# Routing weights of four experts broadcast from SBUF partitions, not from a DRAM copy

### What is the reference?

```python
scores = softmax(xt @ gate_w.T)
top_vals, top_idx = top_k(scores, 2)
combine = sum(one_hot(top_idx, 8) * top_vals[..., None], axis=1)      # tokens x 8
for e in range(8):
    h = silu(xt @ W1[e] + B1[e]) * (xt @ W3[e] + B3[e])
    y += combine[:, e:e+1] * (h @ W2[e] + B2[e])
y += shared_expert(xt)
out = layernorm(x + y)
```

### What was edited?

SyncE no longer stores the eight rows to `weights_dram` and no longer waits for that store. Each broadcast reads its row from the one SBUF partition that holds it (68 to 71 of `sz_a`). On ScalarE `copy_rows` stands ahead of the silu of expert 3 instead of behind it.

```diff
@@ sync
             sp.wait_ge(rows_copied, 1)
-            sp.dma_start(weights_dram, weight_rows).then_inc(rows_stored, 16)
-            sp.wait_ge(rows_stored, 16)
             for n in range(NE - NSPREAD):
-                row = weights_dram[NSPREAD + n:NSPREAD + n + 1]
-                sp.dma_start(broad[n], row.broadcast_to([P, T])).then_inc(weights_broad[n], 16)
+                row = weight_rows[NSPREAD + n:NSPREAD + n + 1]
+                sp.dma_start(broad[n], row.unsqueeze(1).broadcast_to([1, P, T])).then_inc(weights_broad[n], 16)
@@ scalar
             expert_silu(2)
+            copy_rows()
             expert_silu(3)
-            copy_rows()
             copy_weights()
             expert_silu(4)
```

### What did one profiled run look like?

The page is one execution under the profiler, slowest core; times in us unless marked ns, Lnnn a source line. Parts: engine busy times, 40 slices in busy tenths (PEclk is TensorE's granted clock), DMA queues, the critical chain, the costliest instruction groups (busy, mean ns, idle before and its releaser), DMA issues.

```text
span 52.3 us, 917 instructions; the slowest of 8 cores (51.5 to 52.3 us)
## 1 busy us (share of the span) xinstructions
PE 47.8 (91%) x294; PEld 38.6 (74%) x294; DVE 37.3 (71%) x87; ACT 35.7 (68%) x62; POOL 28.4 (54%) x47
## 2 busy tenths in 40 slices
PE   4999989999999999999599999999999999999800
PEld 4998544424469888989399978788888998989600
DVE  0000199999959799968678899777798899966710
ACT  4500667899579999977669766927898479492520
POOL 5988976059500059799900029998998059400000
PEclk9999999999999999999999999999999999999999
DMA  0699899897100000000000000002679410000033
GB/s 0 159 291 229 178 250 266 292 258 273 61 0 0 0 13 0 0 0 6 0 6 0 0 0 0 6 6 55 99 191 257 175 44 0 0 0 0 0 107 93
DMA packets 2581, 4.34 MB, mean 83 GB/s; under 512 B 264, under 2 KB 1288, under 8 KB 2576
## 3 DMA queue, kind: packets, MB, share of 16 engines
q1 hardware_dynamic: 2576, 4.28, 30.2%
HBM read 4.00 MB, written 0.28 MB: 82 GB/s over the span
## 4 chain that ended last, share of the span: by engine, by line
PE 85%; DVE 4%; ACT 4%; issue 2%; ACTq 0%; DVEq 0%
PE psD L265 7%; PE psD L304 6%; PE psZ L258 5%; PE psX L273 4%; PE psX L258 4%; PE psX L259 4%; PE psX L260 4%; PE psZ L260 3%; PE psZ L259 3%; PE psD L258 3%; PE psD L259 3%; PE psD L260 3%; PE psX L386 3%; PE psZ L273 3%; PE psD L309 3%; PE psX L357 2%
## 5 line engine op out<-in xcount | busy, mean ns | idle before, releaser
L738 DVE SCALAR_TENSOR_TENSOR conv<-psX,lead,conv 128x256 f32<-128x256 f32 (+1 forms) x6 | 3.3, 571 | 6.4 <-ACT conv L558 6.3
L265 PE MATMUL psD<-const-float32-0.0 128*128 128x128 f32 x24 | 5.0, 377 | 0.8 <-PEq L1201 0.8
L265 PEld LDWEIGHTS psD<-const-float32-0.0 128*128 128x128 f32 x24 | 4.5, 284 | 0.7 <-issue 0.7
L558 ACT ACTIVATE conv<-psX,lead 128x256 f32<-128x256 f32 (+1 forms) x3 | 1.9, 631 | 3.6 <-PE psX L273 3.6
L1128 POOL TENSOR_TENSOR h_l<-conv,h_h 128x512 fp32r<-128x512 f32 x3 | 3.9, 1307 | 0.3 <-ACT h_h L672 0.2
L1128 POOL TENSOR_TENSOR h_l<-term,h_h 128x512 fp32r<-128x512 f32 x2 | 2.6, 1328 | 2.1 <-ACT h_h L672 2.1
L1117 POOL TENSOR_TENSOR w_l<-w_raw,w_h 128x768 fp32r<-128x768 f32 x2 | 3.6, 1798 | 0.0
L1077 POOL TENSOR_TENSOR decayed_z_c<-ae,sz_c 128x256 f32<-128x256 f32 x1 | 0.7, 735 | 4.6 <-ACT ae L587 4.6
L1104 POOL TENSOR_TENSOR w_l<-w_raw,w_h 128x384 fp32r<-128x384 f32 x3 | 3.1, 1019 | 0.2
L273 PE MATMUL psX<-lead 128*128 128x258 f32 x8 | 3.0, 504 | 0.2 <-DVE conv L738 0.2
L304 PE MATMUL psD<-xconv,wdt_sb 128*128 128x512 f32 x6 | 3.1, 627 | 0.0
(11 more groups left out here) (245 smaller groups left out, 169.8 us busy)
## 6 DMA issues: line engine op xcount, KB each, us to landing
w_raw<-w_dram SPq DMA_DIRECT2D x3, 384.0 KB, 9.6
w_turned<-w_dram SPq DMA_DIRECT2D x1, 576.0 KB, 9.0
ae<-weights_dram SPq DMA_DIRECT2D x2, 256.0 KB, 5.9
xconv<-weights_dram SPq DMA_DIRECT2D x2, 256.0 KB, 7.0
lead<-lead_dram SPq DMA_DIRECT2D x1, 352.0 KB, 3.5
lead<-lead_dram SPq DMA_DIRECT2D x1, 289.0 KB, 3.5
out_dram<-o_tm SPq DMA_DIRECT2D x2, 128.0 KB, 2.0
wdt_sb<-w_dt_dram SPq DMA_DIRECT2D x1, 224.0 KB, 5.2
```

Source lines behind the costliest of these rows:

```text
L265: pe.matmul(dst[:, 0:P], nothing, nothing, start=True, stop=True)
L738: dve.scalar_tensor_tensor(out=to, in0=ps, scalar=const(u, w), in1=to, op0=ALU.mult, op1=ALU.add).then_inc(convolved, 1)
```

### How fast was the old version?

| | |
|---|---|
| time, median of 3 runs | 54.22 us (53.83 to 58.28) |
| time of the profiled execution | 54.14 us |
| its span, slowest core (the 8: 51.5 to 52.3) | 52.3 us |
| granted TensorE clock | 0.983 to 1.000 of full speed |
| PE busy | 47.8 us (91%) |
| DVE busy | 37.3 us (71%) |
| ACT busy | 35.7 us (68%) |
| POOL busy | 28.4 us (54%) |
| chain that ended last | PE 85%, DVE 4%, ACT 4% |
| DMA | 4.34 MB; HBM read 4.00 MB, written 0.28 MB |

### Did it help?

The edit cost 58.0% of the run time.

| | before | after |
|---|---|---|
| time, median (of 6 runs each) | 54.22 us | 85.45 us (85.15 to 87.54) |
| ratio to before, 95% interval | | 1.5804 (1.5726 to 1.5882) |
| time of the profiled execution | 54.14 us | 85.15 us |
| its span, slowest core | 52.3 us | 83.4 us (the 8: 82.4 to 83.4) |
| mean granted TensorE clock, by core | 0.983 to 1.000 | 0.778 to 0.808 |

The medians are over all executions; the ratio and its interval leave out those that ran slow on one or both dies (58.28 and 58.66 us before, 87.54 us after).

The account below looks back on a forecast made before the run. Broadcasts from neighbouring SBUF partitions at 22 to 25 GB/s were to bound the kernel: last row at 76 to 81 us, plus 7.7 us behind it and 1.9 us from span to time, gives 85 to 90; predicted 85 us, range 54 to 89.

Parts of the forecast that it names:

- These neighbours together hand out about what one DMA engine carries: At the source of the four broadcasts: the neighbouring SBUF partitions together give 22 GB/s or somewhat more.
- The rate: Four broadcasts from SBUF: 1.05 MB take 42 to 47 us at 22 to 25 GB/s, last row at 76 to 81.
- the slow end of that sum: Upper end of the forecast time, from the slowest broadcast rate of 22 GB/s: 90 us.
- The part behind the last row: From taking up the last broadcast row to the span's end: 7.7 us, as in the kernel before.
- the fast end: Lower end of the summed 85 to 90 us, taken as the prediction: 85 us.
- Issued 1.9 us earlier: Broadcast issue without the store and its wait: at about 32.8 instead of 34.70, some 1.9 us earlier.
- only the 0.25 us wait lies on the path: VectorE's wait for a broadcast at 41.93: of the earlier issue, only this 0.25 us can be gained.
- gives back about as much: ScalarE's silu 3, now behind the 0.59 us copy, delays gate 3 and loses about the 0.25 us gained.
- The way to the other side: Broadcasts: one-partition reads run as fast as DRAM's, rows land 1.9 us earlier, 54.1 us; within 2% given 23%.

### Why was the prediction right, and where its terms missed?

**The main cause.** All 128 packets of a row, and all four rows, are read from SBUF partitions 68 to 71, and these partitions together give 27.4 GB/s. With that source the kernel takes 85.45 us and not 54.22. With four transfers of the same size read from all 128 partitions of SBUF it took 54.41 us at 330 GB/s. With four source partitions and four DMA engines it took 89.18 us (24.6 GB/s) when the partitions were 68 to 71 and 57.62 us (97 GB/s) when they were 64, 68, 72 and 76. So the limit goes with the neighbouring partitions, with 16 engines as with four. The access pattern of the change, used on the DRAM source, cost nothing (54.44 us).

**"These neighbours together hand out about what one DMA engine carries."** That the four neighbours share one limit was right (24.6 GB/s against 97 GB/s with partitions apart), and it is the step that decided. That this limit is about one engine's rate was the author's estimate; no row of the kernel before showed a read from one partition. The runs put the two rates side by side: the neighbours gave 27.4 GB/s to 16 engines and 24.6 to four, and one busy engine moved 24.3 GB/s (97 by four with partitions apart) or 23.8 (380 GB/s by 16 from 34 to 36 us, read from all 128 partitions). That the one sets the other was not shown. The 260 GB/s of 39 to 41 us before were not those of two broadcasts: of the four, all issued by 36.5, the first landed at 39.8 and the second at 41.9. Two terms of the sum were mis-sized, in opposite directions:

- The rate. The prediction took 22 to 25 GB/s, from the 22 GB/s of one busy engine in the earlier trace rows and somewhat more, and a last row at 76 to 81 us. Measured were 27.4 GB/s for the last three rows and 26.4 over all four, and the last row was taken up at 73.22 us. The first bytes came at 33.5 us, as forecast, so the 3 to 8 us too many are the rate's. (At 22 GB/s four rows take 47.7 us, so the slow end of that sum was 91 us and not 90, and the range ended below it, at 89.)
- The part behind the last row. The prediction carried over 7.7 us from the kernel before. It took 10.2 us: TensorE had stood idle while it waited, and the granted clock was 0.50 to the end and not 1.00. TensorE's work for expert 7 and the layer norm took 6.0 us and not 3.5. That step of the sum failed: the lower clock was not in it, and the term missed 2.5 us.

The forecast of 85 us at the fast end met 85.45 us partly because these two errors have opposite signs. With the last row at its measured time and the clock left at full the sum would have been 73.2 + 7.7 + 1.9 = 82.8 us.

**Issued 1.9 us earlier, of which "only the 0.25 us wait lies on the path".** The first broadcast was issued 2.2 us earlier (32.48 against 34.70). That early rows are worth almost nothing was right and stronger than said: the wait of 0.25 us stood on one core of eight only, and with the tiles all landed by 37 us the kernel still took 54.41 us, where the same order on ScalarE with the rows from DRAM took 54.33 us.

**Silu 3 behind the copy "gives back about as much".** Mis-sized: with the copy moved ahead of silu 3, and nothing else changed, the kernel was 0.24 to 0.58 us slower (54.33 against 54.04 us). The trace shows the cost at one place: TensorE spreads the first weights 0.42 us later, because it must wait for the gate of expert 3, which waits for the silu of expert 3. The price was on every core and the wait that was won back on one. The way to the other side, 54.1 us, would therefore have been about 54.4 us, which is what the kernel with the changed order and a fast source measured.

### What carries over to other kernels?

Price a DMA by where its bytes come from as well as by where they go: broadcasts that read one SBUF partition 128 times ran here at 27.4 GB/s (partitions 68 to 71) and at 26 GB/s (partition 64, from 36 to 40 us), a twelfth of the 330 GB/s that the same number of bytes reached from all partitions. The detour through DRAM, which costs one store and 1.6 us before the first issue, was much the cheaper way: 54.22 against 85.45 us. Before a transfer is moved earlier, look at whether anything waits for it: here the whole wait was 0.25 us, on one core of eight.

### What did the runs show of the hardware?

- The busy DMA share did not tell the bytes: 16 engines at a share of 0.90 moved 27 GB/s when the rows came from single neighbouring partitions, and 330 GB/s at 0.89 when they came from all 128. Here a share near full with a tenth of the usual GB/s went with one crowded source.
- The issues of DMAs were themselves held. Two issues on the SyncE queue that took 0.4 us each before took 6.8 and 9.7 us behind the slow rows, and the 6.8 us stood in the chain that ended last. They were not what limited the rows: with four source partitions side by side the two issues took 3.4 and 3.6 us, and the rows came at 24.6 GB/s.
- The number of DMA engines at work differed with the access pattern: a source of four partitions, each repeated 32 times (4 x 32 x 512), ran on a share of 0.25 to 0.26, which reads as four engines of 16, and the source of one partition repeated 128 times (1 x 128 x 512) on 0.90, for the same 128 packets of 2 KB.
- Rows issued one behind the other on the same queue came faster together when their source partitions lay four apart: four rows at partitions 64, 68, 72 and 76 reached 89 GB/s for a time and took 16.5 us for three rows, where the neighbours took 28.7 us. As the first of these rows took 11.4 us from its issue, hardly less than the 12.1 us with neighbouring sources, the 89 GB/s are read as several rows at once.
- One row of 2 KB in DRAM read 128 times for each tile was no such bottleneck: the traffic ran at up to 260 GB/s in the kernel before, and at 330 GB/s in one slice when the DRAM row was read in the access pattern of the change.
